# Graph layer on one core: one-hot matrices built per set from pairs, clearing on ScalarE, register loads for two positions at a time

**Profiler page.** How to read it: one execution, slowest core, us unless ns; L and a number is a source line. 1 busy time by engine, 2 the same in 40 slices (tenths; PEclk the granted TensorE clock), 3 DMA queues, 4 the chain that set the end, 5 groups by cost and what they waited for, 6 DMA issues and landing times.

```text
span 1049.6 us, 41348 instructions
## 1 busy us (share of the span) xinstructions
PE 841.4 (80%) x15634; PEld 786.1 (75%) x15634; DVE 843.1 (80%) x3298; ACT 489.5 (47%) x861; POOL 678.4 (65%) x426
## 2 busy tenths in 40 slices
PE   1201878989899898988988889889888899887986
PEld 1201778888898898988888888889888898887533
DVE  5898867789877887879886978798869987793666
ACT  0850544454455444545444435444454444441484
POOL 0372888888888888888888858687878782000500
PEclk9655899999999999999999899999999999999898
DMA  7051967587786868776768667768595873420404
GB/s 204 0 187 51 283 144 170 122 191 156 159 192 146 193 127 185 157 160 155 172 141 187 126 148 158 166 139 206 105 213 122 186 156 85 115 63 3 123 0 123
DMA packets 172605, 150.15 MB, mean 143 GB/s; under 512 B 9880, under 2 KB 131584, under 8 KB 172288
## 3 DMA queue, kind: packets, MB, share of 16 engines
q1 hardware_dynamic: 110228, 118.83, 40.0%
q0 software_dynamic: 55872, 25.45, 20.3%
q10 hardware_dynamic: 6316, 3.20, 1.1%
HBM read 139.35 MB, written 8.10 MB: 140 GB/s over the span
## 4 chain that ended last, share of the span: by engine, by line
PE 70%; DVE 13%; issue 8%; POOL 4%; DMA 2%; DVEq 1%; ACTq 1%; ACT 0%; SPq 0%
PE ps L828 31%; PE ps L778 20%; PE ps L804 8%; POOL stage L359 4%; PE ps L814 3%; PE ps L882 2%; PE ps L904 2%; DVE acc L587 2%; DVE stage L629 2%; PE ps L775 1%; DVEq L596 1%; DVE rhot L630 1%; ACTq L396 1%; PE ps L891 1%; PE ps L782 1%
## 5 line engine op out<-in xcount | busy, mean ns | idle before, releaser
L359 POOL DMA_INDIRECT stage<-h_rows,gidx x384 | 621.8, 1619 | 150.3 <-issue 115.2
L778 PE MATMUL ps<-stage,rhot 128*128 128x119 f16 x3672 | 611.1, 228 | 10.9 <-issue 10.8
L629 DVE TENSOR_SCALAR stage<-zk,key 128x358 f16<-128x358 f16 x1224 | 430.9, 352 | 3.3 <-PE ps L778 2.0
L778 PEld LDWEIGHTS ps<-stage,rhot 128*128 128x128 f16 x3672 | 362.7, 99 | 21.2 <-issue 17.8
L828 PE MATMUL ps<-stage,hp 128*128 128x106 f16 x3822 | 312.7, 214 | 15.7 <-issue 15.7
L630 DVE TENSOR_SCALAR rhot<-zk,row 128x128 f16<-128x128 f16 x1224 | 322.3, 263 | 0.0
L828 PE MATMUL ps<-cnt_b,hp 128*128 128x106 f16 x3675 | 307.7, 215 | 7.9 <-issue 7.9
L828 PEld LDWEIGHTS ps<-stage,hp 128*128 128x128 bf16 x3822 | 288.1, 101 | 18.8 <-issue 18.8
L828 PEld LDWEIGHTS ps<-cnt_b,hp 128*128 128x128 bf16 x3675 | 282.8, 102 | 13.4 <-issue 13.4
L431 ACT ACTIVATE stage<-ps 128x510 f32 (+3 forms) x312 | 178.0, 590 | 134.8 <-PE ps L778 129.8
L431 ACT ACTIVATE cnt_b<-ps 128x510 f32 (+3 forms) x300 | 171.0, 589 | 127.2 <-PE ps L778 125.0
(11 more groups left out here) (121 smaller groups left out, 577.2 us busy)
## 6 DMA issues: line engine op xcount, KB each, us to landing
stage<-in_edge_attr SPq DMA_DIRECT2D x64, 384.0 KB, 8.1
stage<-h_rows,gidx POOLq DMA_INDIRECT x384
stage<-in_x ACTq DMA_DIRECT2D x4, 768.0 KB, 8.5
h_rows<-stage SPq DMA_DIRECT2D x1, 3072.0 KB
out_x<-acc SPq DMA_DIRECT2D x12, 256.0 KB
tables<-acc SPq DMA_DIRECT2D x1, 1664.0 KB, 8.7
stage<-in_edge_attr SPq DMA_DIRECT2D x51, 0.5 KB
acc<-in_src SPq DMA_DIRECT2D x1, 768.0 KB
```

What stands on the lines that cost most here:

```text
L359: gp.indirect_dma_start(rows, None, h_rows[:, :], bass.IndirectOffsetOnAxis(ap=idx, axis=0), compute_op=op).then_inc(landed, 16)
L629: nc.vector.tensor_scalar(zhot[:, u % HRING, k, :], zk[:, :], key[:, t:t + 1], None, ALU.is_equal)
L778: last = nc.tensor.matmul(o[:, :, 0:WT] if k == 0 else o[:, :, bass.ds(offs[s * ST + k], WT)], rhot[:, u % RRING, k, :], zhot[:, u % HRING ...
```

**Timings so far.**

| what | value |
|---|---|
| median time | 1039.35 us |
| profiled execution: time, span | 1051.37 us, 1049.6 us |
| busy PE, DVE, ACT, POOL | 80%, 80%, 47%, 65% |
| stretch 200 to 400 us, busy: PE, DVE, POOL | 178.4, 169.7, 168.3 us |
| idle of POOL before each indirect DMA ("issue") | 0.30 us |
| indirect DMA with nothing in its way | 1.54 us |
| first and last indirect DMA of the fetched positions | 102.81, 864.11 us |
| TensorE starts the edge sums of the last fetched position | 902.54 us |
| check of the tables done; first one-hot on DVE | 89.2 us; 99.22 us |
| one pair of `zhot` and `rhot` instructions, start to start | 0.39 us |

**Computes.**

```python
h = relu(layernorm(x))                          # x: 6250 x 128
m = h[src] + edge_attr                          # 206250 edges, sorted by dst
summed = segment_sum(m, dst); deg = segment_sum(1, dst)
z = (1 + eps) * h + summed / maximum(deg, 1)
z = relu(batchnorm(z @ W1 + b1)); z = relu(batchnorm(z @ W2 + b2))
return x + z
```

**Patch.** Four things. `key` and `row` lie in one tensor; ScalarE writes each value of a counted position twice, side by side, into `pairs`, and VectorE builds `zhot` and `rhot` of a set (six tiles) with one `tensor_tensor` each, in place of six `tensor_scalar` each. Two clears of `acc` (6656 and 1064 elements wide) go from VectorE to ScalarE, and VectorE waits for them only before the first add into `acc`. The register loads of TensorE are issued before every second unit for two counted positions, and leave out the first tile of each set, whose offset is not used. The unused `ones_b` goes.

```diff
+    loads_of = [counted[n:n + 2] for n in range(0, len(counted), 2)]
...
+    PQ, QR = -(-NPOS // 4), QS * (ST - 1)
...
-        key = sb("key", [P, NTP], F16)
-        row = sb("row", [P, NTP], F16)
+        keyrow = sb("keyrow", [P, 2, NTP], F16)
+        key, row = keyrow[:, 0, :], keyrow[:, 1, :]
+        pairs = sb("pairs", [P, 2, 2, QT, 2], F16)
...
+            ac.wait_ge(viol_ok, 1)
+            for lo, hi in ((0, 4 * NTP), (7 * NTP, 2 * NACC)):
+                nc.scalar.activation(accf[:, lo:hi], zero_b[:, 0:1].to_broadcast([P, hi - lo]), ACT.Copy).then_inc(acc_zero, 1)
             ac.wait_ge(setup_done, 1)
             slow = ac.value_load(flag[0:1, 0:1], min_val=0, max_val=8 * E)
             with ac.If(slow < 1):
+                def pair(n):
+                    t = counted[n] * QT
+                    nc.scalar.activation(pairs[:, n % 2], keyrow[:, :, t:t + QT].unsqueeze(3).to_broadcast([P, 2, QT, 2]), ACT.Copy).then_inc(pairs_ok, 1)
+
+                pair(0)
                 for i in range(NPOS):
                     if kinds[i] == "C":
                         n = c_nth[i]
+                        if n + 1 < len(counted):
+                            if n:
+                                ac.wait_ge(hot_ready, n * QS)
+                            pair(n + 1)
...
-            ve.wait_ge(viol_ok, 1)
-            nc.vector.memset(accf[:, 0:4 * NTP], 0.0)
-            link(nc.vector.memset(accf[:, 7 * NTP:2 * NACC], 0.0))
...
-                    for k in range(ST):
-                        t = i * QT + s * ST + k
-                        nc.vector.tensor_scalar(zhot[:, u % HRING, k, :], zk[:, :], key[:, t:t + 1], None, ALU.is_equal)
-                        last = nc.vector.tensor_scalar(rhot[:, u % RRING, k, :], zk[:, 0:P], row[:, t:t + 1], None, ALU.is_equal)
+                    if s == 0:
+                        ve.wait_ge(pairs_ok, c_nth[i] + 1)
+                    for j, (hot, width) in enumerate(((zhot[:, u % HRING], ZW), (rhot[:, u % RRING], P))):
+                        shape = [P, ST, width // 2, 2]
+                        value = pairs[:, c_nth[i] % 2, j, s * ST:(s + 1) * ST, :]
+                        last = nc.vector.tensor_tensor(hot.rearrange("p k (w o) -> p k w o", o=2),
+                                                       zk[:, 0:width].rearrange("p (w o) -> p w o", o=2).unsqueeze(1).to_broadcast(shape),
+                                                       value.unsqueeze(2).to_broadcast(shape), ALU.is_equal)
                     last.then_inc(hot_ready, 1)
...
-                def places_in(i):
-
-                    return nc.values_load_multi_w_load_instructions(places_of(i), engines=(PE_ENGINE,), min_val=0, max_val=WS - WT,
-                                                                    skip_runtime_bounds_check_because="the flag says that all places fit")[1]
+                def places_in(group):
+
+                    offs = []
+                    for i in group:
+                        offs += nc.values_load_multi_w_load_instructions(places_of(i), engines=(PE_ENGINE,), min_val=0, max_val=WS - WT,
+                                                                         skip_runtime_bounds_check_because="the flag says that all places fit")[1]
+                    return offs
...
-                    if u + 1 < NU:
-                        offs = places_in(units[u + 1][0])
+                    if u % 2 and u + 1 < NU:
+                        offs = places_in(loads_of[(u + 1) // 2])
```

More of the change, by code:

```diff
@@ L65, in gnn_layer @@
     NBANK, NFOLD = 4, 2
-    PQ = -(-NPOS // 4)
+    PQ, QR = -(-NPOS // 4), QS * (ST - 1)
     K = 16
@@ L138, in gnn_layer @@
         hp = sb("hp", [P, 3, NBLK, D], BF16)
-        key = sb("key", [P, NTP], F16)
-        row = sb("row", [P, NTP], F16)
+        keyrow = sb("keyrow", [P, 2, NTP], F16)
+        key, row = keyrow[:, 0, :], keyrow[:, 1, :]
+        pairs = sb("pairs", [P, 2, 2, QT, 2], F16)
         rel = sb("rel", [P, NTP], BF16)
         gidx = sb("gidx", [P, NFETCH], I32)
-        places = sb("places", [P, PQ * (QT + QS)], I32)
+        places = sb("places", [P, PQ * (QR + QS)], I32)
         xkey = sb("xkey", [P, NSET], F16)
@@ L164, in gnn_layer @@
         ones = sb("ones", [P, P])
-        ones_b = sb("ones_b", [P, P], BF16)
         zero_b = sb("zero_b", [P, P], BF16)
@@ L194, in gnn_layer @@
         firsts, viol_ok, viol_sum = sem("firsts"), sem("viol_ok"), sem("viol_sum")
+        pairs_ok = sem("pairs_ok")
         tables_ok, tables_out, tables_in = sem("tables_ok"), sem("tables_out"), sem("tables_in")
@@ L239, in places_of @@
         def places_of(i):
-            g, t = i // PQ, i % PQ * QT
-            return places[32 * g:32 * g + 1, t:t + QT]
+            g, t = i // PQ, i % PQ * QR
+            return places[32 * g:32 * g + 1, t:t + QR]
         def bases_of(g):
-            return places[32 * g:32 * g + 1, PQ * QT:PQ * QT + min(PQ, NPOS - g * PQ)]
+            return places[32 * g:32 * g + 1, PQ * QR:PQ * QR + min(PQ, NPOS - g * PQ)]
         def columns_of(i):
-            g, t = i // PQ, PQ * (QT + 1) + i % PQ * (QS - 1)
+            g, t = i // PQ, PQ * (QR + 1) + i % PQ * (QS - 1)
             return places[32 * g:32 * g + 1, t:t + QS - 1]
@@ L297, in _ @@
             with sp.Else():
+                sp.wait_ge(tables_out, 16)
                 sp.dma_start(sd.rearrange("p a t -> p (a t)"), tables).then_inc(tables_in, 16)
@@ L332, in _ @@
             nc.gpsimd.memset(ones[:, :], 1.0).then_inc(c_fill, 1)
-            nc.gpsimd.memset(ones_b[:, :], 1.0)
             nc.gpsimd.memset(zero_b[:, :], 0.0)
@@ L503, in _ @@
             link(nc.vector.tensor_tensor(relf, idxT[:, 0], bt, ALU.subtract))
-            nc.vector.tensor_copy(row[:, :], idxT[:, 2])
-            nc.vector.scalar_tensor_tensor(out=key[:, :], in0=idxT[:, 1], scalar=float(WT), in1=relf, op0=ALU.mult, op1=ALU.add)
+            nc.vector.tensor_copy(row, idxT[:, 2])
+            nc.vector.scalar_tensor_tensor(out=key, in0=idxT[:, 1], scalar=float(WT), in1=relf, op0=ALU.mult, op1=ALU.add)
             link(nc.vector.scalar_tensor_tensor(out=idxT[:, 1], in0=idxT[:, 1], scalar=float(P), in1=idxT[:, 2], op0=ALU.mult, op1=ALU.add))
@@ L529, in _ @@
                 mine = places[32 * g:32 * g + 1]
-                lo, hi = g * PQ * QT, min(NT, (g + 1) * PQ * QT)
                 first, end = g * PQ, min(NPOS, (g + 1) * PQ)
                 last = min(end, NQUAD)
-                nc.vector.tensor_copy(mine[:, 0:hi - lo], relf[32 * g:32 * g + 1, lo:hi])
-                nc.vector.tensor_copy(mine[:, PQ * QT:PQ * QT + end - first], bt[32 * g:32 * g + 1, first * QT:(end - 1) * QT + 1:QT])
-                nc.vector.tensor_copy(mine[:, PQ * (QT + 1):PQ * (QT + 1) + (last - first) * (QS - 1)].rearrange("p (i s) -> p i s", s=QS - 1),
+                nc.vector.tensor_copy(mine[:, 0:(last - first) * QR].rearrange("p (i t) -> p i t", t=ST - 1),
+                                      offv[32 * g:32 * g + 1, first * QS:last * QS, 1:ST])
+                nc.vector.tensor_copy(mine[:, PQ * QR:PQ * QR + end - first], bt[32 * g:32 * g + 1, first * QT:(end - 1) * QT + 1:QT])
+                nc.vector.tensor_copy(mine[:, PQ * (QR + 1):PQ * (QR + 1) + (last - first) * (QS - 1)].rearrange("p (i s) -> p i s", s=QS - 1),
                                       cols[32 * g:32 * g + 1, first:last, 1:QS])
@@ L572, in _ @@
             ve.wait_ge(part_done, 3 * len(XC))
-            ve.wait_ge(acc_zero, 1)
             ve.wait_ge(h_out, 32)
@@ L635, in _ @@
                         count_hots(unit[0], s)
+                        if s == 2 and u == 2:
+                            ve.wait_ge(acc_zero, 3)
                         if s == 2 and u >= 2:
@@ L777, in count @@
                         for k in range(ST):
-                            last = nc.tensor.matmul(o[:, :, 0:WT] if k == 0 else o[:, :, bass.ds(offs[s * ST + k], WT)], rhot[:, u % RRING, k, :],
+                            last = nc.tensor.matmul(o[:, :, 0:WT] if k == 0 else o[:, :, bass.ds(offs[(c_nth[i] % 2 * QS + s) * (ST - 1) + k - 1], WT)], rhot[:, u % RRING, k, :],
                                                     zhot[:, u % HRING, k, j * AR * WT:(j + 1) * AR * WT].rearrange("p (a w) -> p a w", a=AR),
@@ L833, in product @@
                     return some
-                offs = places_in(0)
+                offs = places_in(loads_of[0])
                 for b in range(NBANK):
```

**Predicted.** TensorE paced the edge stage before; gains of 8 to 16 us would give about 1027. Slower gathers were expected to take over: 1039 + (940 - 902), near 1070, less for waits not overlapping, so 1060, range 1022 to 1115.

**After the run.** The kernel now needs 3.3% more time.

The kernel after took 1076.84 us (median of four, 1075.07 to 1080.02) beside 1041.18 before: ratio 1.033, 95% interval 1.027 to 1.039. It is slower by 3.3%.

The account below looks back on a forecast made before the run.

Parts of the forecast that it names:

- The gathers: GpSimd, edge stage: two-input VectorE work, 335 us, holds gathers up to a 2.2 us cycle; fetched positions then pace the kernel.
- The size of the extra: GpSimd's gather time over 1.54 us: 30 us before for about 80 us of two-input work, 120 us more after.
- The prediction's strongest case against itself: Single VectorE instructions let gathers in between; cycle under 2.06 us, kernel ends at 1027; faster by over 1% given 0.25.
- The register loads: TensorE's idle before the edge sums, 41 us in all: one sixth fewer loads gives up to 7 us.
- The clearing: Setup: VectorE gains 6.6 us, ScalarE needs about 8; first one-hot hardly moves, gathers start 6 us sooner.
- The waits for one-hots: Edge stage: VectorE's one-hots hold TensorE up 7.5 us in 600, some 11 in all, which may go.
- The sum: Whole kernel: gains of 8 to 16 us, about 1027, against gathers as pace, near 1070; 1060 taken.

**Why the prediction was right or wrong.**

The change has two costs of about equal size and two gains (the clearing, and fewer register loads). With `zhot` and `rhot` built by twelve tensor_scalar a set as before, the clearing on ScalarE and 20 register loads before every unit, the kernel took 1025.1 us, 0.980 of before. Joining the loads of two units took that to 1057.8; building the one-hots by two-input tensor_tensor took it to 1053.8; both together are the change, 1076.8. Each alone costs 29 to 33 us, both 52. The main cause of the 3.3% is thus double: **gathers held up by VectorE's two-input instructions, and TensorE's stop at a burst of 40 register loads**.

**The gathers: right.** A gather is one indirect DMA that GpSimd issues. The prediction said that a gather waits for two-input work of VectorE, that 204 sets would bring about 335 us of it, that the cycle of a gather would grow to 2.2 us, and that the gathers, done 35 us before TensorE needs them, would then set the pace. The new instructions start 1.19 and 0.47 us apart, 339 us in all; a gather with its issue takes (930.4 - 95.9) / 387 = 2.16 us; GpSimd has 66% of the chain that ended last, in place of 4%. With only `rhot` built from two inputs the extra fell from 0.31 to 0.11 us a gather, the chain went back to TensorE, and the time to 1055.1, that of the kernel with no such one-hot.

**The size of the extra: near.** 120 us more of waiting was forecast by the rate of the edge one-hots; it was 90 (30.7 to 120.6), and 68 with 20 loads before every unit. The rate per microsecond of such work is no constant: a gather waits only where it starts. In the trace the 211 gathers that start under such an instruction take 0.57 us more, the 177 others 0.01. The prediction's strongest case against itself, that single instructions let a gather in between them, is in part real: of the 118 gathers that start under `zhot`, the longer one-hot instruction (1.2 us), 82 got in before `rhot` and 33 waited for both. It did not save the kernel, since the 118 took 0.84 us more each in the mean, 99 of the 120.6 us. The Trainium skill, page "SBUF — State Buffer", section "Who interferes with whom", says that a VectorE instruction with two inputs in SBUF contends with a GpSimd instruction that reads SBUF, and not with one that only writes. The trace agrees as far as that the gathers wait, 1.54 us at most in the timeline shown; that it is their read of the indices would fit a wait that lies at the start, but no run separates it.

**The register loads: wrong, and the step that failed.** The prediction gave "up to 7 us" of gain for one sixth fewer loads, "less if two short bursts hid better than a long one", and so put the case at no gain at worst. Fewer loads alone do gain: the stops before the edge sums fell from 39.6 to 29.0 us. But joining the bursts costs more than that: stops of 0.57 us a unit became 1.8 us every second unit, some 20 us more in all (50.4 us for 29.0), and the time rose by 33 us, by 23 with the new one-hots. An estimate from the stops of 20, 24 and 40 loads is that 0.6 us of each burst is hidden, and of a joined one only once. The granted clock goes the same way, less clearly: with the old one-hots its means over the four timed executions are 0.941 to 0.956 with single bursts and 0.928 to 0.947 with joined ones; the shortfall from full speed, summed over 110 to 950 us of the trace, is 14 us with single bursts (20 loads before every unit) and 15 with joined ones there, and 12 and 31 with the new one-hots. How the 33 us divide between stops and clock stays open: the two profiled executions behind the stops quoted here took 1032.6 and 1047.5 us, the slowest and the fastest of their kernels, so that the traces compare 15 us of the 33.

**The clearing: right.** It was forecast that the first one-hot would hardly move and the gathers start 6 us sooner: 2.6 and 6.9 us. With the old one-hots, which wait for no pairs, the first one-hot starts at 92.1 in place of 99.2, so the clearing let it start 7 us sooner and the pairs took most of that back. These 7 us and the 10.6 us of stops add up to the 17.7 us that the kernel at 1025.1 gained; no run has either alone.

**The waits for one-hots: right and small.** 11 us were forecast to go; 7.5 us in 600 became 0.6. VectorE's 194 us less busy time bought nothing more, since it was never the pace.

**The sum.** 1060 was forecast, 1076.8 measured, within 1022 to 1115. The whole change without the joining took 1053.8, so the forecast was close for the part it had understood, and the missing 17 us are near the 23 that the joined register loads cost. The prediction's own sum, 1039 + (940 - 902), is 1077 and not the "near 1070" that it wrote; that 1077 meets the measured time is luck. In the trace TensorE starts the edge sums of the last fetched position at 929.4 us, 27 us later than before (902.5) and not 38, and the two profiled executions lie 24 us apart (1051.4 and 1075.1) where the medians lie 36 apart, since the one of before was slower than its timed ones. The sum, moreover, had no cost for the joined loads. In the traces those edge sums start at 881.8 us with the old one-hots and 20 loads before every unit, at 900.0 with the loads joined, at 904.6 with the new one-hots, and at 929.4 with both.

**What to carry to other kernels.**

Before making one engine lighter, ask what the new form of its instructions shares with the others: here 194 us less work on VectorE, which was not the pace, cost 19 to 29 us on GpSimd, which was 35 us from being it. Two bursts of 20 register loads stopped TensorE for 1.1 us together and one of 40 for 1.8 to 2.0; cut the number of loads, not the number of bursts. And when a change has several parts, time them in a two by two: here the clearing and the fewer loads, without the new one-hots and without the joining, were 2% faster than the kernel before.

**What the runs showed of the hardware.**

- A gather waits where it starts, for the two-input instruction of VectorE that is then running: 82 of the 118 that start under `zhot` take longer by what is left of it, within 0.05 us. 33 wait for the next one, `rhot`, as well, up to 3.08 us against 1.54; what decides between the two is open. Beside tensor_scalar in 16-bit types a gather stays near 1.54: in the kernel before, the 338 gathers that start outside two-input work take 0.03 us over in the mean, 95% of them at most 1.69 us.
- A tensor_tensor of 2148 16-bit elements a partition took 1.27 us where one input is a pair of equal values repeated along each tile's row and the other is one row repeated for six tiles: 2148 / 1.19 = 1.8 elements a nanosecond, start to start.
- The lower clock follows long stops of TensorE. Here in the changed kernel, windows of 4 us: busy time (and number of instructions) of matmuls, weight loads, VectorE, ScalarE and GpSimd, then granted clock, then the DMA engines' share and GB/s:

```profile
246.00:250.00 4.00, 1.60 (x51) 1.26 (x48) 2.12 (x4) 0.83 (x2) 3.39 (x3) 1.00 0.49 56
250.00:254.00 4.00, 0.00 (x0) 0.00 (x0) 0.00 (x0) 0.00 (x0) 3.39 (x3) 0.67 1.02 300
254.00:258.00 4.00, 1.73 (x33) 1.76 (x37) 0.00 (x0) 0.00 (x0) 3.39 (x3) 0.50 0.93 164
258.00:262.00 4.00, 4.00 (x56) 3.62 (x48) 0.00 (x0) 1.78 (x4) 3.39 (x3) 0.55 0.52 118
262.00:266.00 4.00, 4.00 (x81) 4.00 (x79) 2.89 (x8) 2.34 (x5) 3.34 (x3) 1.00 1.18 292
```

  TensorE stood for 8.7 us waiting for gathered rows; the granted clock fell to 0.50 of full speed, 1.2 GHz, and stayed there for some 5 us of the work after. Between 110 and 950 us the changed kernel has 31 stops of 1.8 us or more and a clock under 0.9 right after 12 of them; the same kernel with 20 loads before every unit 11 such stops and 5; the kernel before 14 and 6. Of stops from 1.0 to 1.5 us none was followed by it in these three (11, 12 and 14 stops); in the kernel with the one-hots alone one of 12 was. A stop that grows from 0.8 to 1.8 us can thus cost more than its length.
